# Second attention: a table of values times Wo per batch, normalised weights, queries by float32r products

### What does this kernel compute?

```python
def layernorm(x, g, b):
    mu = jnp.mean(x, axis=-1, keepdims=True)
    var = jnp.var(x, axis=-1, keepdims=True)
    return (x - mu) * jax.lax.rsqrt(var + EPS) * g + b
B, N, D = hidden_states.shape                    # 4, 1024, 256
M = encoder_hidden_states.shape[1]               # 77
q = (hidden_states @ Wq).reshape(B, N, NH, HD).transpose(0, 2, 1, 3)
k = (encoder_hidden_states @ Wk).reshape(B, M, NH, HD).transpose(0, 2, 1, 3)
v = (encoder_hidden_states @ Wv).reshape(B, M, NH, HD).transpose(0, 2, 1, 3)
q = layernorm(q, q_gamma, q_beta)
k = layernorm(k, k_gamma, k_beta)
scores = jnp.einsum('bhnd,bhmd->bhnm', q, k) * scale
attn = jax.nn.softmax(scores, axis=-1)
out = jnp.einsum('bhnm,bhmd->bhnd', attn, v)
out = out.transpose(0, 2, 1, 3).reshape(B, N, INNER)
return out @ Wo + bo
```

### What does the change do?

The value projection and Wo are multiplied once per batch in the setup, to a table of one row per head and key (`vwo`, ten blocks of 128 rows by 256 columns). In the main loop the exponentials are normalised by GpSimd ahead of their transposition, and one product of ten matrices with the table gives the output; the transposes of the attention rows, VectorE's scaling of them and the split product with Wo are gone. The output bias is a row of the table. The query projection goes by float32r in three products, with Wq and the activations split into high and low parts. The setup computes keys and values transposed, all four batches together, with the square sums and the spreading of the reciprocal roots as products with masks. The offsets of the pipeline move, and the split of Wo during experts 0 is gone.

```diff
@@ setup @@
+            @block.gpsimd
+            def _(pool):
+                pool.memset(v_pairs[:], 0.0).then_inc(pads, 1)
+                ...
+                pool.affine_select(out=spots, in_=spots, compare_op=ALU.is_ge, fill=0.0, base=HD - 1,
+                                   pattern=[[-1, G * P]], channel_multiplier=HD).then_inc(heads_ready, 1)
+                pool.memset(k_pairs[:], 0.0).then_inc(pads, 1)
             @block.tensor
             def _(pe):
+                pe.wait_ge(heads_ready, PAIR + 1)
+                for g in range(G):
+                    of_keys(g)
+                    if g:
+                        square_sums(g - 1)
+                    of_values(g)
+                square_sums(G - 1)
+                ...
+                through_wo(0)
+                pe.wait_ge(rstd_ready, 1)
+                for g in range(G):
+                    spread_rstd(g)
+                for n in range(1, NB):
+                    through_wo(n)
             @block.scalar
             def _(act):
+                ...
+                act.wait_ge(wq_centred, 1)
+                act.copy(wq_hi[:], wq[:]).then_inc(wq_hi_ready, 1)
+                for i in range(BANKS * NB):
+                    n, b = divmod(i, BANKS)
+                    act.wait_ge(vwo_done, i + 1)
+                    act.copy(vwo[:, n, 2 * b:2 * b + 2, :].rearrange("p j d -> p (j d)"), o_ps[:, i % 2, :]
+                             ).then_inc(vwo_taken, 1)
             @block.vector
             def _(dve):
+                ...
+                link(dve.tensor_scalar(var[:], var_ps[0:HEADS, 0:NS], 1.0 / HD, EPS, ALU.mult, ALU.add))
+                rsqrt(dve, chain, rstd[:], var[:], tmp[:])
+                dve.sem_inc(rstd_ready, 1)
+                centre(dve, chain, wq, means, HD)
+                dve.sem_inc(wq_centred, 1)
+                ...
@@ main loop @@
+                def normalize(n, t):
+                    wait(pool, rsum_ready, n, t)
+                    ...
+                    for a, s0, s1, to in ((0, 0, S, main[:, :, 0:S]), (1, 0, P - S, main[:, :, S:P]),
+                                          (1, P - S, S, rest[:, :, 0:REST])):
+                        pool.tensor_tensor(to, e[:, :, a, s0:s1],
+                                           scale[:, :, a:a + 1].to_broadcast([P, G, s1 - s0]), ALU.mult
+                                           ).then_inc(en_ready, 1)
-                        for u in range(2):
-                            pool.tensor_tensor(oT_lo[:, at, :], oT[:, at, :], oT_hi[:, at, :].bitcast(F32), ALU.subtract
-                                               ).then_inc(o_lo_ready, 1)
-                        pool.tensor_tensor(y_sb[:, t % 2, :], y_sb[:, t % 2, :], bo_b[:], ALU.add).then_inc(bo_added, 1)
                 def project_q(n, k, t, u):
-                        last = pe.matmul(bank, xT[:, j * P:(j + 1) * P], wq[:, j, u * 512:(u + 1) * 512],
-                                         start=(j == 0), stop=(j == KC - 1))
+                        last = product(bank, xT_hi[:, j * P:(j + 1) * P], xT_lo[:, j * P:(j + 1) * P],
+                                       wq_hi[:, j, at], wq_lo[:, j, at], j == 0, j == KC - 1)
                 def output(n, k, t):
-                    for j in range(IC):
-                        last = product(bank[:, 0:D], oT_hi[:, j, :], oT_lo[:, j, :], wo_hi[:, j, :], wo_lo[:, j, :],
-                                       j == 0, j == IC - 1)
+                    for j in range(JT):
+                        last = pe.matmul(y_ps[:, t % 2, 0:D], eT[:, j, :], vwo[:, n, j, :],
+                                         start=(j == 0), stop=(j == JT - 1))
@@ VectorE, main loop @@
+                        dve.tensor_tensor(xT_lo[:], work[:, bank_of("xT", 0), 0:KC * P], xT_hi[:].bitcast(F32),
+                                          ALU.subtract).then_inc(freed["xT"], 1)
-                        dve.tensor_tensor(o_sb[:, k % 2, :].rearrange("p (h d) -> p h d", d=HD),
-                                          o_ps[:, :, :].rearrange("p b (h d) -> p (b h) d", d=HD),
-                                          rsum[:, :].rearrange("p (h a) -> p h a", a=1).to_broadcast([P, HEADS, HD]),
-                                          ALU.mult).then_inc(o_taken, 1)
```

More of the change, by code:

```diff
@@ L912, in kept @@
         return keep.enter_context(nc.sbuf_tensor("a1_" + name, shape, F32))
-    w.wq, w.wk, w.wv = (kept(n, [P, KC, INNER]) for n in ("wq", "wk", "wv"))
-    w.wo_hi, w.wo_lo = (keep.enter_context(nc.sbuf_tensor("a1_" + n, [P, INNER // P, D], F32R)) for n in ("wo_hi", "wo_lo"))
+    w.space = kept("space", [P, 4, KC * INNER])
+    w.wq, w.wk, w.wv = (w.space[:, i, :].rearrange("p (k n) -> p k n", k=KC) for i in range(3))
+    w.wo = w.space[:, 3, :].rearrange("p (j d) -> p j d", d=D)
     w.wk_in, w.w_in = (keep.enter_context(nc.semaphore("a1_" + n)) for n in ("wk_in", "w_in"))
@@ L983, in _ @@
                          b2.rearrange("(a e) h -> a (e h)", a=1).to_broadcast([P, E * D])).then_inc(b2_in, 16)
[L984 to L985 removed]
+            for dst, src in ((a1.wv, Wv1), (a1.wq, Wq1), (a1.wo, Wo1)):
                 sp.dma_start(dst[:], src.rearrange("(k p) n -> p k n", p=P)).then_inc(a1.w_in, 16)
@@ L1084, in pair @@
                 take_h(i, 1)
-            def split_wo():
-                act.wait_ge(wo_in, 16)
-                act.copy(a1.wo_hi[:], wo[:]).then_inc(wo_hi_ready, 1)
             for b in range(2):
                 take_x(0, b)
-            pairs(act, pair, split_wo)
+            pairs(act, pair)
         @block.vector
@@ L1134, in attention_1 @@
     WC = PAIR * S
+    REST = WC - P
+    SLOT32 = 32
+    WIDE = P + SLOT32
     ROWS = HEADS * S
-    JT = -(-ROWS // P)
-    OH = 512 // HD
-    OB = -(-HEADS // OH)
+    JT = G + G // 4
     SB = -(-G // 3)
-    IC = INNER // P
+    NS = NB * S
     K0 = len(r0.gates)
[L1142 to L1155, removed]
+    SPARE = REST
+    assert 0 < REST < SLOT32 and S < P and PAIR * HD == P and G % 4 == 0
     with ExitStack() as c:
@@ L1187, in attention_1 @@
-            k_turned, k_placed, pads, gate_turned = (sem2(s) for s in ("k_turned", "k_placed", "pads", "gate_turned"))
-            k_squared, k_scaled, k_by_gamma = (sem2(s) for s in ("k_squared", "k_scaled", "k_by_gamma"))
+            v_pairs = sb2("v_pairs", [P, NB, G, WIDE])
+            k_raw = sb2("k_raw", [P, G, NS])
+            k_sq = sb2("k_sq", [P, 2, NS])
+            k_n = sb2("k_n", [P, 2, NS])
+            of_head = sb2("of_head", [P, G, HEADS])
+            to_head = sb2("to_head", [HEADS, G, P])
@@ new lines, in attention_1 @@
+            var, rstd, tmp = sb2("var", [HEADS, NS]), sb2("rstd", [HEADS, NS]), sb2("tmp", [HEADS, NS])
+            gk2, betak2 = sb2("gk2", [P, 1]), sb2("betak2", [P, 1])
+            means = sb2("means", [P, KC * HEADS])
+            pool_chain = sem2("pool_chain")
+            k_done, v_done, k_squared, k_taken, v_placed = (
+                sem2(s) for s in ("k_done", "v_done", "k_squared", "k_taken", "v_placed"))
+            var_done, rstd_ready, spread, k_normed, k_placed = (
+                sem2(s) for s in ("var_done", "rstd_ready", "spread", "k_normed", "k_placed"))
@@ L1189, in attention_1 @@
+            pads, heads_ready, gate_turned, wq_hi_ready, wq_centred = (
+                sem2(s) for s in ("pads", "heads_ready", "gate_turned", "wq_hi_ready", "wq_centred"))
+            vwo_done, vwo_taken, bo_placed = (sem2(s) for s in ("vwo_done", "vwo_taken", "bo_placed"))
             k_ps = c2.enter_context(nc.psum_tensor("a1s_k_ps", [P, 2, 512], F32))
             v_ps = c2.enter_context(nc.psum_tensor("a1s_v_ps", [P, 2, 512], F32))
-            kT_ps = c2.enter_context(nc.psum_tensor("a1s_kT_ps", [P, 2, 512], F32))
+            var_ps = c2.enter_context(nc.psum_tensor("a1s_var_ps", [P, 512], F32))
@@ L1212, in _ @@
-                sp.wait_ge(v_moved, 16 * len(pieces))
+                for n in range(NB):
+                    sp.wait_ge(vwo_taken, BANKS * (n + 1))
+                    sp.dma_start(vwo[SPARE:SPARE + 1, n, G, :], bo.rearrange("(a d) -> a d", a=1)).then_inc(bo_placed, 16)
+                sp.wait_ge(bo_placed, 16 * NB)
             @block.gpsimd
             def _(pool):
-                pool.memset(k_pairs[:], 0.0).then_inc(pads, 1)
-                pool.memset(v_rows[:], 0.0).then_inc(pads, 1)
@@ L1219, in per_column @@
[L1219 to L1237, removed]
+                pool.memset(v_pairs[:], 0.0).then_inc(pads, 1)
+                pool.memset(of_head[:], 0.0).then_inc(pool_chain, 1)
@@ new lines, in _ @@
+                pool.memset(to_head[:], 1.0).then_inc(pool_chain, 1)
+                pool.wait_ge(pool_chain, 2)
+                flat = of_head[:, :, :].rearrange("p g h -> p (g h)")
+                for h in range(PAIR):
+                    pool.memset(flat[h * HD:(h + 1) * HD, h:G * HEADS:HEADS + PAIR], 1.0).then_inc(heads_ready, 1)
+                spots = to_head[:, :, :].rearrange("h g p -> h (g p)")
```

(186 more changed lines are left out.)

234 lines of the change are left out of this document (79 added, 155 removed).

### What does the profiler show before the change?

How to read it: one execution, slowest core, us unless ns; L and a number is a source line. 1 busy time by engine, 2 the same in 40 slices (tenths; PEclk the granted TensorE clock), 3 DMA queues, 4 the chain that set the end, 5 groups by cost and what they waited for, 6 DMA issues and landing times. The chain is left out here.

```text
span 1587.5 us, 25425 instructions
## 1 busy us (share of the span) xinstructions
PE 1361.4 (86%) x7555; PEld 1038.1 (65%) x7556; DVE 1009.9 (64%) x2310; ACT 615.4 (39%) x1194; POOL 460.9 (29%) x572
## 2 busy tenths in 40 slices
PE   6999997339999999844899999999999726999996
PEld 3455455326676666422687878787878626999996
DVE  4574645643222222466899999899999864666662
ACT  2333321012121121212556565656565314567553
POOL 2110100012222222343245454444442304343321
PEclk9999998569999999977999999999999857999998
DMA  5000000831212222111011111111110134353300
GB/s 153 3 1 27 26 0 32 312 126 60 66 56 63 63 60 63 31 27 45 8 41 34 51 34 51 35 51 34 51 34 31 45 139 153 113 172 119 102 19 6
DMA packets 76760, 100.69 MB, mean 63 GB/s; under 512 B 18781, under 2 KB 63577, under 8 KB 76285
## 3 DMA queue, kind: packets, MB, share of 16 engines
q1 hardware_dynamic: 64189, 67.14, 12.8%
q0 software_dynamic: 11648, 32.14, 6.8%
q10 hardware_dynamic: 832, 0.26, 0.1%
HBM read 67.91 MB, written 31.46 MB: 63 GB/s over the span
## 5 line engine op out<-in xcount | busy, mean ns | idle before, releaser
L1077 ACT ACTIVATE e_hT<-e_hT_ps 128x512 f32<-128x512 f32 x72 | 43.3, 602 | 246.4 <-PE e_hT_ps L1033 246.4
L1055 PE MATMUL e_y_ps<-e_w,e_hT 128*128 x576 | 133.4, 385 | 0.0
L1041 PE MATMUL e_h_ps<-e_w,e_xT 128*128 x288 | 131.3, 599 | 0.9 <-ACT e_xT L1071 0.9
L1497 PE MATMUL a_work<-a_wq,a1m_xT 128*128 128x512 f32 x256 | 126.1, 618 | 2.5 <-ACT a1m_xT L1592 2.5
L1111 DVE TENSOR_TENSOR e_y<-e_y_ps,e_b_b 128x256 f32<-128x256 f32 x72 | 30.6, 425 | 143.8 <-PE e_y_ps L1055 143.8
L1055 PEld LDWEIGHTS e_y_ps<-e_w,e_hT 128*128 128x128 f32 x576 | 106.5, 190 | 15.4 <-issue 0.3
L1105 DVE TENSOR_TENSOR e_h<-e_h_ps,e_b_b 128x512 f32<-128x512 f32 x72 | 49.8, 692 | 94.4 <-PE e_h_ps L1041 94.4
L1980 PE MATMUL e_y_ps<-e_w_hi,e_hT_hi 128*128 128x256 f32 x320 | 92.6, 289 | 12.8 <-DVE e_hT_lo L2111 12.8
L1420 POOL TENSOR_TENSOR a1m_oT_lo<-a1m_oT,a1m_oT_hi 128x512 fp32r<-128x512 f32 x64 | 80.0, 1272 | 75.6 <-ACT a1m_oT_hi L1599 75.6
L1525 PE MATMUL a_o_ps<-a_v_rows,a1m_eT 128*128 (+3 forms) x704 | 97.4, 294 | 1.8 <-ACT a1m_eT L1622 1.8
L1525 PEld LDWEIGHTS a_o_ps<-a_v_rows,a1m_eT 128*128 128x128 f32 x704 | 94.1, 191 | 2.9 <-ACT a1m_eT L1622 2.8
(11 more groups left out here) (271 smaller groups left out, 3637.8 us busy)
## 6 DMA issues: line engine op xcount, KB each, us to landing
x_sb<-in_L_ffn_w_dram SPq DMA_DIRECT2D x16, 1024.0 KB, 7.9
y_scratch<-e_y SPq DMA_DIRECT2D x72, 128.0 KB, 1.8
xn_scratch<-a0m_xn SPq DMA_DIRECT2D x4, 1024.0 KB, 4.5
e_w<-in_L_ffn_W_dram SPq DMA_DIRECT2D x2, 2048.0 KB, 10.3
e_w<-in_L_ffn_W_dram SPq DMA_DIRECT2D x4, 1024.0 KB, 14.8
xm_scratch<-a1m_xn SPq DMA_DIRECT2D x32, 128.0 KB, 1.8
xm_scratch<-x_sb SPq DMA_DIRECT2D x32, 128.0 KB, 1.8
out_dram<-x_sb SPq DMA_DIRECT2D x32, 128.0 KB, 1.8
```

Of the source, the lines that this page charges most:

```text
L1041: last = pe.matmul(h_ps[:, b, :], xT[:, b, k * P:(k + 1) * P], w1[:, k, es[b], :], start=(k == 0), stop=(k == KC - 1))
L1055: last = pe.matmul(y_ps[:, b, 0:D], hT[:, b, j * P:(j + 1) * P], w2[:, j, es[b], :], start=(j == 0), stop=(j == HC - 1))
L1497: last = pe.matmul(bank, xT[:, j * P:(j + 1) * P], wq[:, j, u * 512:(u + 1) * 512], start=(j == 0), stop=(j == KC - 1))
```

### What were the times without the change?

| What | Value |
|---|---|
| median of three runs | 1592.35 us |
| span of the profiled execution | 1587.5 us |
| 860 to 940 us, busy of 80 us: TensorE / VectorE / ScalarE / GpSimd | 78.84 / 75.57 / 46.26 / 37.00 us |
| granted TensorE clock in that stretch | 1.00 |
| value products and split output products of one tile, TensorE | 906.97 to 912.67, 5.70 us |
| eight transposes of the attention rows of one tile | 1.12 us |
| five passes of experts 0's second product (256 columns) | 1.24 us |

### Did it help?

New time over old: 1.0097, so slower.

The changed kernel takes 1607.83 us (median of four runs, 1604.31 to 1609.51) against 1593.06 us for the kernel before in the same comparison: a ratio of 1.0097, 95% interval 1.0078 to 1.0115, 14.8 us slower.

The account below looks back on a forecast made before the run. The prediction took the main loop as bound on TensorE and VectorE, then on VectorE alone after the change. It summed 1592 - 14 (loop) - 2 (split of Wo) + 24 (setup) = 1600 us, range 1572 to 1618.

Parts of the forecast that it names:

- VectorE sets the pace and TensorE gets room: Main loop: TensorE's tile falls to an estimated 13 us, so VectorE alone sets the pace.
- VectorE's tile, added up to 15.45 us, 14 us saved in 32 tiles: Main loop: VectorE's tile goes from 15.88 us to 15.1 with waits unchanged, 15.45 with new ones; 14 us saved.
- GpSimd's normalisation holds up tensor_scalars of the moments: Main loop: GpSimd's new normalisation, some 2.8 us, starts just ahead of the moments' tensor_scalars, which wait for its running instruction.
- The hold-ups of the kernel before: VectorE's main loop: existing waits behind GpSimd, such as the reciprocal root's shift at 1.19 us, its neighbours 0.18.
- the new subtraction: VectorE's main loop: making the low part of the 256-wide activations adds an estimated 0.42 us a tile.
- The longer setup gives the loop's gain back: Setup of attention 1: grows from 60.4 us to about 84 us, 24 more.
- root, centring and copy: Setup: TensorE waits about 12 us through the root, the centring and the copy of Wq.
- the product with Wo: Setup: TensorE multiplies through Wo in 128 passes of 0.22 us, three quarters of it last.
- Two microseconds saved, as the split of Wo during experts 0 is gone: Experts 0, ahead of the setup: dropping the split of Wo saves about 2 us.
- The strongest way to the other side: Main loop: normalisation falls beside reductions only, tile 14.5 us, 44 us saved, kernel 1570 us; chance of faster 0.33.

### Why was the prediction right in its direction and too low?

The main cause of the measured 14.8 us: the setup grew by 19.4 us (60.4 to 79.8 us), and the main loop, 32 tiles long, did not get its tile shorter (15.88 to 15.87 us), because GpSimd's new normalisation ran beside VectorE's small operations of the moments and held them up by 2.00 us a tile, and because VectorE waited 0.82 us a tile for the high part of the activations. With GpSimd's normalisation started some microseconds later and nothing else changed, the same kernel took 1551.0 us instead of 1607.8: that place of the normalisation is worth 57 us, more than the whole loss.

Point by point:

- VectorE sets the pace and TensorE gets room: right. The forecast had TensorE's work shrink until VectorE alone set the tile; TensorE was busy 200 of 240 us after the change (235 before) and waited 3.6 us a tile for VectorE's low part of the activations.
- VectorE's tile, added up to 15.45 us, 14 us saved in 32 tiles: this is the step that failed. Measured were 15.87 us, and the loop's 6.9 us came from its end and not from its tiles. Three terms of the sum were wrong.
  - GpSimd's normalisation holds up tensor_scalars of the moments: the mechanism was right, the term was mis-sized. The forecast put it at some 0.35 us; the moments rose by 2.00. A product and a fused operation on two SBUF operands were held as well, 1.23 and 0.46 us in place of 0.16.
  - The hold-ups of the kernel before stayed in the sum, though the GpSimd work behind them went with the change: the reciprocal root fell by 1.33 us and the two instructions that combine the experts by 0.49 (1.58 to 1.09). These two nearly cancel the 2.00 us. So this part of the sum came out near by luck: one term was 1.65 us too low, the other 1.82 too high.
  - VectorE's wait of 0.82 us for the high part of the activations was put at nothing; ScalarE made that part behind the exponentials. With its copy moved ahead of them alone, the kernel took 1579.1 us. The forecast priced the new subtraction (0.42 us, as measured) and not the place of the copy that feeds it.
- The longer setup gives the loop's gain back: right in its direction, 19.4 us more against the forecast 24. Its pieces were near (masks 8.0 against 9, projections 26.2 against 23, root, centring and copy 12.9 against 12). Too high was the product with Wo: 128 passes at 0.22 us would be 28 us; measured were about 4.8 us for each batch, 19 us, as half of the passes have weights of only 32 columns, sixteen of them in 1.07 us. The 4.6 us too many hid part of what the loop failed to save. With the masks made ahead of the clearing of the value blocks, and the first batch's table copied ahead of the high part of Wq, the setup took 68.4 us and the kernel 1591.1 us.
- Two microseconds saved, as the split of Wo during experts 0 is gone: not seen. The setup starts 2.5 us later than before, at 661.32 us, and at 660.5 to 663.8 us in the traces of the experiments. Why was not tried.
- The strongest way to the other side, a tile of 14.5 us and 1570 us if the normalisation fell beside reductions only: that is what happened once VectorE's row sums, which start the normalisation, were moved next to the maxima, with 14.07 us and 1547.7 us.

In the changed kernel's trace the maxima, which read PSUM, took 1.11 and 0.47 us; beside GpSimd's running normalisation they took 1.06 and 0.46 us in the kernel with the row sums moved. A reduction of SBUF was not held up either: in the setup of the kernel before, one that started at 683.49 us, beside an addition of GpSimd's from 682.54 to 684.89 us, took 1.22 us, and in the main loop one of as many columns takes 1.21. Small operations on SBUF that were not reductions were held up. The Trainium skill, page "SBUF — State Buffer", section "Who interferes with whom", says so: a VectorE instruction with two SBUF inputs contends with a GpSimd instruction that reads SBUF, a tensor_scalar can do so in its two-port modes, reductions never do on this chip, and the loser waits for the whole instruction. The trace agrees: 1.23 us beside GpSimd against 0.16 us away from it for the product of two columns, 0.86 against 0.16 for a tensor_scalar, and reductions as long as elsewhere.

### What carries over to other kernels?

Work given to GpSimd is not free for VectorE: look at what VectorE does in the microseconds after the signal that starts it, and at what VectorE gets back where GpSimd's old work goes. Let the signal stand ahead of reductions or of operations that read PSUM, and keep chains of tiny SBUF operations away; here that place alone was worth 57 to 60 us of 1608. Busy time hides such a hold-up: the sign is an operation on a few columns that ends when the neighbour engine's instruction does. With the row sums and the high part both moved, the kernel took 1543.6 us, against 1594.3 for the kernel before in the same comparison.

### What did the runs show of the hardware?

- Sixteen passes of 256 columns with 128-column weights took 3.80 us in the setup, sixteen with 32-column weights, written to four different 32-partition strips, 1.07 us: 3.6 times as fast. The Trainium skill, page "TensorEngine Tiling (Array Packing)", section "Theoretical Speedup", gives up to 4x for a dimension of 32 or less; the trace agrees.
- TensorE's granted clock was 1.00, its level of 2.4 GHz, in the main loop before, and 0.92 in the mean from 860 to 1100 us after, where TensorE stood still 3.6 us in each tile. Behind such a stop the clock was 0.50, the level of 1.2 GHz, from 953.8 to 957.9 us, and the float32r passes of the query projection started 0.43 us apart; from 958 us it was 1.00, and they started 0.23 us apart. With the row sums moved the mean was 0.96 to 0.98 and the stop 1.82 us. In the changed kernel's slot from 940.48 to 956.35 us VectorE's one recorded wait was for ScalarE, so no cost of the lower clock is seen there; no run tried it alone.
